# Sign convolutions and attention on one core: the final operations a chunk later, the weighting of the values in halves around the score tile, and six probability blocks summed by DMA

## The chip, the cores and the metric

The kernel runs on one core of one Trainium2 chip. The metric is the device time in microseconds (us) of one execution; the median of 3 runs is shown below. Lower is better. The output must agree with the reference.

## The reference, cut to what matters

Two layers follow each other on 32 images of 64 channels and 56 x 56 pixels. The first makes signs of the input, convolves, normalizes over the batch, does so a second time with other weights and adds the input. The second is an attention over the 3136 pixels of each image:

```python
def _L0_conv_ref(x, w_a, gamma_a, beta_a, w_b, gamma_b, beta_b):
    residual = x
    h = bin_conv3x3(x, w_a, stride=1)
    h = batch_norm(h, gamma_a, beta_a)
    h = bin_conv3x3(h, w_b, stride=1)
    h = batch_norm(h, gamma_b, beta_b)
    return residual + h

def _L1_conv_ref(x, Wq, bq, Wk, bk, Wv, bv, gamma):
    xf = x.reshape(b, c, n)
    q = jnp.einsum('oc,bcn->bon', Wq, xf) + bq[None, :, None]
    k = jnp.einsum('oc,bcn->bon', Wk, xf) + bk[None, :, None]
    v = jnp.einsum('oc,bcn->bon', Wv, xf) + bv[None, :, None]
    att = jax.nn.softmax(jnp.einsum('bcn,bcm->bnm', q, k), axis=-1)
    out = jnp.einsum('bcm,bnm->bcn', v, att)
    return gamma[0] * out.reshape(b, c, h, w) + x
```

## The kernel before

The first 420 us of the span do the two convolutions and what the attention needs first; the change does not touch them. The attention then goes through 16 pairs of images. A pair's 3136 queries are cut into 7 chunks of 448, its keys into 25 blocks of 128 (the last has 64), and a step is one block of keys against one chunk of queries: 7 x 25 = 175 steps for a pair, 2800 in all. Both images of a pair are done in every step.

In one step, TensorE computes the scores (`score`, L729, four matmuls of 64 x 64, bf16, 448 columns, side by side in the array) into one of three PSUM slots, the ring; ScalarE takes their exponential into `probs` in SBUF (L914). TensorE also computes one tile of scores in the other orientation (`tile`, L714), 46 steps ahead, of which VectorE takes the maximum over the keys (`reduce_tile`, L1019); the softmax's shift comes from these maxima. Last, TensorE multiplies the probabilities of 18 steps earlier with the values (`weigh`, L746, f32, which takes two passes per matmul: eight passes of 448 columns, four side by side) and adds them up in two PSUM banks. The order in a step is score, tile, weigh, then tasks.

Tasks use the ring's slots too: the sums of a chunk's probabilities (`z`, L701), the projection of new values (`v`, L683), of queries and keys (`unit`, L674), and the transposition of the shifts (`shift`, L689). Every use of a slot, in the order of the program (`TURNS`), waits until the use three turns earlier has been taken out by its engine (`free`). In steps with no task, a tile therefore waits for the exponential of the step before, and a score for the reduction of two steps before.

The sum of probabilities of a chunk: GpSimd adds up blocks 0 to 15 in SBUF (L589, 15 additions of 128 x 896 f32), and TensorE takes that sum and blocks 16 to 24 (10 sources, each for two images, two passes: 40 passes, four side by side) at lag 6, that is in step 5 of the next chunk (`Z_LAG`). ScalarE copies the result out (L898), SP sends it to DRAM and back in another shape (`z_to_dram` L461, `z_from_dram` L465), VectorE joins and inverts (`join` L1032, `invert` L1037), SP sends the inverse out and broadcasts it in (L471, L478).

The end of a chunk: after its last `weigh`, ScalarE copies one bank to `weighted` (L859), VectorE adds the other (`combine`, L1041), and the next chunk's first `weigh` waits for that. Six steps later VectorE multiplies with the inverse (`scale`, L1046), one step later it adds bias and image (`result`, L1051), after which SP stores the chunk (L484). These are the final operations; they stand on VectorE's queue between the reductions. `weighted` is a part of the tensor `sums`.

Other work that the change moves: ScalarE scales the next pair's convolution output chunk by chunk into the image buffer (`scale_conv`, L882, at `X2_STEPS`), and GpSimd adds the image to it by two accumulating DMAs per pair (`add_x`, L576, behind the additions in `X2_BEHIND`). The shifts and the queries and keys are split into three bf16 parts by ScalarE and GpSimd (L549 to L566, behind the additions in `UNIT_BEHIND` and `SHIFT_BEHIND`); SP writes the parts to DRAM and reads them back where they are used (L450, L454, L441). A shift's task is at `SHIFT_STEPS`, SP takes it out 9 steps later, and the first score of the chunk waits for it.

Each queue runs in the order in which the program was written, steps in order; within a step the order is that of the functions `body` of each engine.

## Time and profile before

| | |
|---|---|
| median of 3 runs | 4672.07 us (4670.31 to 4675.95) |
| the profiled execution | 4673.85 us |
| its span in the profile | 4672.1 us |
| first score of the first pair | 420.6 us |
| busy share of PE, DVE, ACT, POOL | 93%, 77%, 67%, 80% |
| DMA, mean over the span | 42 GB/s |

The profile is one execution, taken by the hardware profiler. PE is TensorE, PEld its weight loads, DVE VectorE, ACT ScalarE, POOL GpSimd, SP SyncE. L746 is line 746 of the kernel. A matmul's duration in a row includes its way through the array, so matmuls that follow each other overlap, and the distance of two starts tells more than a duration. In the views, "out<-in" are the names of the tensors written and read, with their shapes; the bracket at the end of a row is the idle time of the engine before it and what ended it.

### The profile page before, as it was taken

Reading aid. Unit: us, or ns where it says so; the run is one execution under the profiler, and the core shown is the slowest. Engines: PE = TensorE matmul, PEld = TensorE weight load, DVE = VectorE, ACT = ScalarE, POOL = GpSimd, SP = SyncE. Lnnn points to the kernel's source line nnn. Section 1 sums busy time; section 2 is a strip of 40 time slices with the busy share of each in tenths; the row PEclk is TensorE's granted clock in tenths of the full one; section 3 lists DMA queues with packets and bytes.
Section 4 is the critical chain, followed back from the end, with each engine's and each line's share of the span. In section 5 each row is a group of like instructions: output and inputs, shape, how many; then the busy total and the mean of one; then the engine's idle time right before and its main releaser. Section 6 shows DMA issues by size and latency. Waiting matters only on the chain.

```text
span 4672.1 us, 124111 instructions
## 1 busy us (share of the span) xinstructions
PE 4334.8 (93%) x53224; PEld 1680.0 (36%) x53224; DVE 3580.6 (77%) x3800; ACT 3147.0 (67%) x3914; POOL 3750.2 (80%) x2016
## 2 busy tenths in 40 slices
PE   7886999999999999999999999999999999999998
PEld 4552333333333333333333333333333333333333
DVE  3556787878878777878878787877878787887873
ACT  7873666666666666666666666666667666666665
POOL 0003888889888888889888888988888888988887
PEclk9996999999999999999999999999999999999999
DMA  9651201111111101111120111111110111111000
GB/s 257 167 164 29 43 14 38 27 35 32 35 30 24 40 17 38 27 35 30 29 36 16 39 25 39 27 35 30 28 37 14 38 27 35 32 28 30 16 14 18
DMA packets 172568, 195.73 MB, mean 42 GB/s; under 512 B 95120, under 2 KB 157680, under 8 KB 169840
## 3 DMA queue, kind: packets, MB, share of 16 engines
q1 hardware_dynamic: 167696, 163.69, 14.7%
q0 software_dynamic: 4320, 24.09, 3.0%
q8 instruction: 418, 6.85, 0.6%
q14 instruction: 134, 1.10, 0.1%
HBM read 110.64 MB, written 49.99 MB: 34 GB/s over the span
## 4 chain that ended last, share of the span: by engine, by line
PE 72%; DVE 13%; ACT 7%; issue 4%; DMA 3%; POOL 1%; SPq 0%; ACTq 0%; POOLq 0%; DVEq 0%
PE bank L746 36%; PE ring L714 12%; PE ring L729 10%; PE ring L701 9%; DVE maxes L1019 6%; DVE sums L1046 3%; DVE xbuf L1051 3%; ACT big L914 2%; PE ring L683 2%; DMA xbuf<-in_x 2%; ACT sums L799 1%; ACT qk L799 1%; ACT values L799 1%; PE ring L689 1%; ACT big L805 1%
## 5 line engine op out<-in xcount | busy, mean ns | idle before, releaser
L1019 DVE TENSOR_REDUCE maxes<-ring 128x2 f32<-128x896 f32 x2800 | 3024.9, 1090 | 814.7 <-PE ring L714 706.1
L589 POOL TENSOR_TENSOR sums<-sums,big 128x896 f32<-128x896 f32 x1568 | 3341.1, 2131 | 99.0 <-ACT big L914 0.5
L914 ACT ACTIVATE big<-ring 128x896 f32<-128x896 f32 (+1 forms) x2800 | 2560.4, 916 | 801.5 <-PE ring L729 755.9
L746 PE MATMUL bank<-big,values 64*64 64x448 f32 x22400 | 2595.2, 538 | 12.9 <-DVE sums L1041 12.9
L729 PE MATMUL ring<-qk 51*64 51x448 bf16 x11200 | 1029.3, 357 | 176.0 <-DVE maxes L1019 169.0
L714 PE MATMUL ring<-qk 48*64 48x448 bf16 x11200 | 1056.4, 368 | 60.0 <-DMA qk<-part_rows 25.9
L746 PEld LDWEIGHTS bank<-big,values 64*64 64x64 f32 x22400 | 806.2, 134 | 222.2 <-DVE sums L1041 35.1
L714 PEld LDWEIGHTS ring<-qk 48*64 48x64 bf16 x11200 | 320.4, 104 | 1073.6 <-ACT big L914 988.6
L729 PEld LDWEIGHTS ring<-qk 51*64 51x64 bf16 x11200 | 321.7, 104 | 1052.5 <-DVE maxes L1019 706.0
L701 PE MATMUL ring<-big,ones 128*32 128x448 f32 x4032 | 444.7, 542 | 0.0
L898 ACT ACTIVATE big<-ring 128x448 f32<-128x448 f32 x112 | 60.8, 543 | 461.6 <-PE ring L701 461.6
L533 POOL MEMSET qk<- 128x3200 bf16 x2 | 5.5, 2766 | 325.5 <-DVEq L1006 325.5
L589 POOL TENSOR_TENSOR sums<-big 128x896 f32<-128x896 f32 x112 | 233.9, 2088 | 17.1 <-ACT big L914 17.1
L561 POOL TENSOR_TENSOR shift_rest<-shift_rest,shift 8x128 f32<-8x128 f32 (+1 forms) x112 | 46.8, 417 | 242.8 <-ACT shift_rest L869 242.8
L969 DVE BATCH_NORM_STATS2 values<-big 128x6 f32<-128x448 f16 x160 | 88.2, 614 | 164.4 <-ACT big L805 164.3
L701 PEld LDWEIGHTS ring<-big,ones 128*32 128x32 f32 x4032 | 133.4, 110 | 221.6 <-issue 221.6
L566 POOL TENSOR_TENSOR shift<-shift_rest,shift 8x128 bf16<-8x128 f32 (+1 forms) x112 | 46.7, 417 | 206.3 <-ACT shift L874 206.3
L1051 DVE SCALAR_TENSOR_TENSOR xbuf<-sums,small,xbuf 128x448 f32<-128x448 f32 x112 | 169.2, 1511 | 0.1
L1046 DVE SCALAR_TENSOR_TENSOR sums<-sums,col,big 128x448 f32<-128x448 f32 x112 | 156.4, 1396 | 3.0 <-DMA big<-inverse_rows 2.9
L683 PEld LDWEIGHTS ring<-wv,xbuf 128*128 128x128 f32 (+1 forms) x800 | 99.3, 194 | 80.0 <-DVE maxes L1019 80.0
L683 PE MATMUL ring<-wv,xbuf 128*128 128x128 f32 (+1 forms) x800 | 122.0, 295 | 2.9 <-DVE maxes L1019 2.9
L891 ACT ACTIVATE values<-ring 128x512 f32<-128x512 f32 (+1 forms) x112 | 61.5, 549 | 87.0 <-PE ring L683 87.0
(88 smaller groups left out, 1562.6 us busy)
## 6 DMA issues: line engine op xcount, KB each, us to landing
xbuf<-in_x SPq DMA_DIRECT2D x17, 1568.0 KB, 11.2
big<-inverse_rows SPq DMA_DIRECT2D x224, 112.0 KB, 3.0
out<-xbuf SPq DMA_DIRECT2D x112, 224.0 KB, 2.0
xbuf<-in_x POOLq DMA_DIRECT2D x15, 896.0 KB, 7.8
conv_rows<-big SPq DMA_DIRECT2D x16, 784.0 KB, 5.6
big<-conv_rows SPq DMA_DIRECT2D x15, 784.0 KB, 4.4
xbuf<-in_x POOLq DMA_DIRECT2D x15, 672.0 KB, 8.3
qk<-part_rows SPq DMA_DIRECT2D x96, 98.0 KB
```

The lines of the kernel that those rows point to most:

```text
L589: nc.gpsimd.tensor_tensor(acc, sl[0] if n == 0 else acc, sl[-1], ALU.add).then_inc(pool_added, 1)
L683: m = nc.tensor.matmul(misc[0:rows, 128 * g:128 * g + 128], xbuf[:, par, 128 * j:128 * j + rows], wv[:, :], start=True, stop=True)
L701: m = nc.tensor.matmul(misc[32 * i:32 * i + 32, 0:CW], ones[:, 0:32], source[b], start=(k < 2), stop=(k >= len(sources) - 2))
L714: t = nc.tensor.matmul(ring[slot][h:h + 64, b, 0:CW], qT[parity(p)][lo:lo + TERM_ROWS, 128 * j + h:128 * j + h + 64], kT[parity(p)][lo:lo ...
L729: m = nc.tensor.matmul(ring[slot][h:h + 64, b, 0:CW], kT[par][lo:lo + SCORE_ROWS, 128 * j + h:128 * j + h + 64], qT[par][lo:lo + SCORE_ROW ...
L746: m = nc.tensor.matmul(banks[h][CH * b:CH * b + CH, 0:CW], v[parity(p)][keys, j, CH * b:CH * b + CH], probs[keys, j, b, :], start=(j == 0) ...
L799: nc.scalar.activation(signs[g % SIGN_SLOTS][lo:lo + CH, i, 1:1 + SIDE, 1:1 + SIDE], rows, ACT.Sign, bias=bias[lo:lo + CH], scale=part_sca ...
L914: nc.scalar.activation(slot(j, rows), ring[slot_of("score", p, s)][0:rows, :, 0:CW], ACT.Exp).then_inc(exp_done, 1)
L969: nc.vector.bn_stats(stats[:, n * CHUNKS + c, :], chunk(c))
L1019: nc.vector.tensor_reduce(maxes[0:rows, :, j, c], ring[slot][0:rows, :, 0:CW], AX, ALU.max).then_inc(reduced, 1)
L1046: nc.vector.scalar_tensor_tensor(weighted, weighted, C("gamma"), inv_z, ALU.mult, ALU.mult).then_inc(scaled, 1)
L1051: nc.vector.scalar_tensor_tensor(xs, weighted, S("gbv"), xs, ALU.add, ALU.add).then_inc(chunk_done, 1)
```

## The change

The final operations `scale` and `result` both move to lag 31 (`Z_LAG + 25`), which is the step in which TensorE does the next chunk's sums; `weighted` becomes a tensor of its own. `weigh` is split into two halves of 224 columns, one between `score` and `tile`, one after `tile`; a chunk's first `weigh`, which starts the banks, stays whole, in the first place. GpSimd now adds 14 blocks (13 additions), TensorE takes five (20 to 24), and six, in three pairs, are summed by DMA in two sums: SP copies blocks 4 and 5 into `sum_dma` at step 7, GpSimd issues an accumulating DMA of blocks 8 and 9 behind its addition number 5 (block 10) and one of blocks 13 and 14 behind number 9 (block 16). Each transfer is 896 KB and waits for the one before. The sums then have 8 sources, 32 passes. Steps and places of other work are shifted with it.

```diff
--- before.py
+++ after.py
@@ -43,14 +43,21 @@
 Z_OUT_LAG = Z_LAG + 2
 Z_SUM_LAG = Z_LAG + 9
 COMBINE_LAG = PV_LAG
-SCALE_LAG = PV_LAG + 6
-OUT_LAG = PV_LAG + 7
+
+SCALE_LAG = OUT_LAG = Z_LAG + 25
 TAIL = OUT_LAG + 6
 RING = 3
 
 
-PE_FIRST = 16
-POOL_BLOCKS = list(range(PE_FIRST))
+PE_FIRST = 20
+
+
+DMA_PAIRS = [(4, 5), (8, 9), (13, 14)]
+DMA_BLOCKS = [b for pair in DMA_PAIRS for b in pair]
+DMA_BEHIND = {5: 1, 9: 2}
+DMA_ADDS = len(DMA_PAIRS) - 1
+COPY_STEP = 7
+POOL_BLOCKS = [b for b in range(PE_FIRST) if b not in DMA_BLOCKS]
 POOL_OPS = [tuple(POOL_BLOCKS[:2])] + [(b,) for b in POOL_BLOCKS[2:]]
 POOL_ADDS = len(POOL_OPS)
 
@@ -63,8 +70,8 @@
 V_GROUPS = -(-BLOCKS // V_GROUP)
 
 
-X2_STEPS = [1, 3, 9, 11, 13, 15, 31]
-X2_BEHIND = [(0, 10, 0, 4), (1, 8, 4, 7)]
+X2_STEPS = [2, 8, 10, 12, 14, 16, 36]
+X2_BEHIND = [(0, 9, 0, 4), (1, 10, 4, 7)]
 
 
 UNIT_STEPS = [58, 83]
@@ -72,13 +79,13 @@
 SHIFT_STEPS = [-16, 7, 33, 53, 83, 108, 133]
 
 UNIT_MID, UNIT_OUT = 6, 13
-SHIFT_MID, SHIFT_OUT = 5, 9
+SHIFT_MID, SHIFT_OUT = 5, 10
 PARTS_STEP = UNIT_STEPS[-1] + UNIT_OUT + 2
 SPLITS = 3
 
 
-UNIT_BEHIND = [(1, 2, 5, 9), (1, 3, 5, 9)]
-SHIFT_BEHIND = [(1, 6, 4, 6), (0, 0, 3, 5), (0, 1, 4, 6), (0, 2, 1, 3), (0, 3, 4, 6), (0, 4, 4, 6), (0, 5, 4, 6)]
+UNIT_BEHIND = [(1, 2, 4, 7), (1, 3, 4, 7)]
+SHIFT_BEHIND = [(1, 6, 5, 7), (0, 0, 4, 6), (0, 1, 5, 7), (0, 2, 2, 5), (0, 3, 5, 7), (0, 4, 5, 7), (0, 5, 5, 7)]
 
 FIRST_V = [2, 6, 10, 14, 18, 22]
 FIRST_SHIFT = 29
@@ -191,7 +198,8 @@
         v = [values[:, PADDED * i:PADDED * (i + 1)].rearrange("p (a b) -> p a b", b=128) for i in range(2)]
         sums = sb("sums", [128, 2, 2, 2 * CW])
         sum_pool = sums[:, 1]
-        weighted = sums[:, 0, 0, 0:CW]
+        sum_dma = sums[:, 0]
+        weighted = sb("weighted", [128, CW])[:, :]
         parts = [sb(f"part{i}", [128, CW], bf16) for i in range(3)]
         unit_rest = sb("unit_rest", [128, CW])
         shift_rest = sb("shift_rest", [8, 128])
@@ -280,6 +288,8 @@
         exp_done = sem("exp_done")
         pv_done = sem("pv_done")
         pool_added = sem("pool_added")
+        dma_copied = sem("dma_copied")
+        dma_added = sem("dma_added")
         z_out = sem("z_out")
         z_in = sem("z_in")
         z_joined = sem("z_joined")
@@ -376,6 +386,11 @@
                 if at_pair >= 0 and 0 <= at_step and (at_pair == p or at_step < STEPS):
                     out += [(q, n) for k, q, n in tasks_at(at_pair, at_step) if k == kind]
             return out
+
+        def pair_of(n):
+
+            first, second = DMA_PAIRS[n]
+            return probs[:, first:second + 1:second - first, :, :].rearrange("p s b n -> p s (b n)")
 
         @block.sync
         def _(sp):
@@ -464,6 +479,14 @@
                 sp.wait_ge(z_out, at(p, 16 * CHUNKS, 16 * (c + 1)))
                 sp.dma_start(z_in4[:, :, :], z_dram.rearrange("s (p k) -> p s k", k=4)).then_inc(z_in, 16)
 
+            def copy_pair(p, c):
+
+                if c > 0 or not is_first(p):
+
+                    sp.wait_ge(z_ready, at(p, CHUNKS, c))
+                sp.wait_ge(exp_done, at(p, STEPS, c * BLOCKS + DMA_PAIRS[0][-1] + 1))
+                sp.dma_start(sum_dma, pair_of(0)).then_inc(dma_copied, 16)
+
             def inverse_to_dram(p, c):
                 sp.wait_ge(inverted, at(p, CHUNKS, c + 1))
                 if c > 0 or not is_first(p):
@@ -485,6 +508,8 @@
 
             def body(p, carry, prep):
                 for s in steps_of(prep):
+                    if s < STEPS and s % BLOCKS == COPY_STEP:
+                        copy_pair(p, s // BLOCKS)
                     if at_out := chunk_of(p, s, OUT_LAG + 1, carry):
                         store(*at_out)
                     if prep and s == X2_STEPS[-1] + 2 and p + 2 < PAIRS:
@@ -587,6 +612,14 @@
                         pool.wait_ge(exp_done, at(p, STEPS, c * BLOCKS + blocks[-1] + 1))
                         sl = [slot(b, 128) for b in blocks]
                         nc.gpsimd.tensor_tensor(acc, sl[0] if n == 0 else acc, sl[-1], ALU.add).then_inc(pool_added, 1)
+                        if n in DMA_BEHIND:
+                            k = DMA_BEHIND[n]
+
+                            pool.wait_ge(dma_copied, at(p, 16 * CHUNKS, 16 * (c + 1)))
+                            if k > 1 or c > 0 or not is_first(p):
+                                pool.wait_ge(dma_added, at(p, 16 * CHUNKS * DMA_ADDS, 16 * (c * DMA_ADDS + k - 1)))
+                            pool.wait_ge(exp_done, at(p, STEPS, c * BLOCKS + DMA_PAIRS[k][-1] + 1))
+                            nc.gpsimd.dma_start(sum_dma, pair_of(k), accum_op=ALU.add).then_inc(dma_added, 16)
                         for i, (chunk, behind, lo, hi) in enumerate(X2_BEHIND):
                             if (c, n) == (chunk, behind) and prep:
                                 add_x(nxt(p, 1), i, lo, hi)
@@ -691,7 +724,8 @@
                     a = acc_of(p, n)
                     pe.wait_ge(exp_done, at(p, STEPS, (n + 1) * BLOCKS))
                     pe.wait_ge(pool_added, at(p, CHUNKS * POOL_ADDS, (n + 1) * POOL_ADDS))
-                    added = [sum_pool[:, a]]
+                    pe.wait_ge(dma_added, at(p, 16 * CHUNKS * DMA_ADDS, 16 * (n + 1) * DMA_ADDS))
+                    added = [sum_pool[:, a], sum_dma[:, 0], sum_dma[:, 1]]
                     sources = [[acc[:, CW * b:CW * b + CW] for b in range(2)] for acc in added]
                     sources += [[probs[:, j, b, :] for b in range(2)] for j in range(PE_FIRST, BLOCKS)]
 
@@ -731,30 +765,39 @@
                                              qT[par][lo:lo + SCORE_ROWS, c * CW:(c + 1) * CW], start=True, stop=True)
                 m.then_inc(scores_ready, 1)
 
-            def weigh(p, s, last):
+            def weigh(p, s, last, part):
+
                 c, j = divmod(s, BLOCKS)
-                if j == 0 and (c > 0 or not is_first(p)):
+                if part == 0 and j == 0 and (c > 0 or not is_first(p)):
 
                     pe.wait_ge(combined, at(p, CHUNKS, c))
 
-                if last:
+                if last and part == 0:
                     pe.wait_ge(exp_done, at(p, STEPS, s + 1))
+
+                if j == 0 and part == 1:
+                    return
+                cols = slice(CW // 2 * part, CW // 2 * part + CW // 2) if j > 0 else slice(0, CW)
 
                 for h in range(2):
                     keys = slice(64 * h, 64 * h + 64)
                     for b in range(2):
-                        m = nc.tensor.matmul(banks[h][CH * b:CH * b + CH, 0:CW], v[parity(p)][keys, j, CH * b:CH * b + CH],
-                                             probs[keys, j, b, :], start=(j == 0), stop=(j == BLOCKS - 1))
-                m.then_inc(pv_done, 1)
+                        m = nc.tensor.matmul(banks[h][CH * b:CH * b + CH, cols], v[parity(p)][keys, j, CH * b:CH * b + CH],
+                                             probs[keys, j, b, cols], start=(j == 0), stop=(j == BLOCKS - 1 and part == 1))
+                if part == 1 or j == 0:
+                    m.then_inc(pv_done, 1)
 
             def body(p, carry, prep):
                 for s in steps_of(prep):
                     if s < STEPS:
                         score(p, s)
-                        if of_step := tile_of(p, s, prep):
-                            tile(*of_step)
-                    if (s >= PV_LAG or carry) and s - PV_LAG < STEPS:
-                        weigh(*back(p, s - PV_LAG), s >= STEPS)
+                    weighs = (s >= PV_LAG or carry) and s - PV_LAG < STEPS
+                    if weighs:
+                        weigh(*back(p, s - PV_LAG), s >= STEPS, 0)
+                    if s < STEPS and (of_step := tile_of(p, s, prep)):
+                        tile(*of_step)
+                    if weighs:
+                        weigh(*back(p, s - PV_LAG), s >= STEPS, 1)
                     for kind, q, n in tasks_at(p, s):
                         task(kind, q, n)
 
@@ -909,6 +952,11 @@
                     if j in POOL_BLOCKS:
                         n = [n for n, o in enumerate(POOL_OPS) if j in o][0]
                         act.wait_ge(pool_added, at(p, CHUNKS * POOL_ADDS, (c - 1) * POOL_ADDS + n + 1))
+                    elif j in DMA_PAIRS[0]:
+                        act.wait_ge(dma_copied, at(p, 16 * CHUNKS, 16 * c))
+                    elif j in DMA_BLOCKS:
+                        n = [n for n, o in enumerate(DMA_PAIRS) if j in o][0]
+                        act.wait_ge(dma_added, at(p, 16 * CHUNKS * DMA_ADDS, 16 * ((c - 1) * DMA_ADDS + n)))
                     elif j == PE_FIRST:
                         act.wait_ge(z_ready, at(p, CHUNKS, c))
                 nc.scalar.activation(slot(j, rows), ring[slot_of("score", p, s)][0:rows, :, 0:CW], ACT.Exp).then_inc(exp_done, 1)
```

## Rows read from the trace of the kernel before

**Rows 1.** The page: busy time by engine, and the last chain by line.

```profile
PE 4334.8 (93%) x53224; PEld 1680.0 (36%) x53224; DVE 3580.6 (77%) x3800; ACT 3147.0 (67%) x3914; POOL 3750.2 (80%) x2016
...
PE bank L746 36%; PE ring L714 12%; PE ring L729 10%; PE ring L701 9%; DVE maxes L1019 6%; DVE sums L1046 3%; DVE xbuf L1051 3%; ACT big L914 2%; PE ring L683 2%; DMA xbuf<-in_x 2%; ACT sums L799 1%; ACT qk L799 1%; ACT values L799 1%; PE ring L689 1%; ACT big L805 1%
```

**Rows 2.** The waits of PE: total us, times, longest.

```profile
PE ring L729 <- DVE maxes L1019: 169.0, 171, 1.6
```

**Rows 3.** Two lines of VectorE by source: ns min/median/max, first and last start.

```profile
L1046 DVE SCALAR_TENSOR_TENSOR sums<-sums,col,big x112: 685/1474/2587, 489.3 to 4668.2; 128x448 f32<-128x448 f32 x112
...
L1051 DVE SCALAR_TENSOR_TENSOR xbuf<-sums,small,xbuf x112: 685/1502/2401, 491.7 to 4668.9; 128x448 f32<-128x448 f32 x112
```

**Rows 4.** PE's timeline: start us, us, line, op, count, idle before.

```profile
2309.89 0.38 PE L729 MATMUL ring<-qk 51*64 51x448 bf16 x4 [1.59 <-DVE maxes L1019]
...
2437.24 0.36 PE L729 MATMUL ring<-qk 51*64 51x448 bf16 x4
...
2438.59 0.36 PE L729 MATMUL ring<-qk 51*64 51x448 bf16 x4
...
2443.66 0.36 PE L729 MATMUL ring<-qk 51*64 51x448 bf16 x4
...
2448.36 0.36 PE L729 MATMUL ring<-qk 51*64 51x448 bf16 x4
...
2461.47 0.36 PE L729 MATMUL ring<-qk 51*64 51x448 bf16 x4
...
2463.82 0.38 PE L729 MATMUL ring<-qk 51*64 51x448 bf16 x4 [1.03 <-DVE maxes L1019]
...
4609.74 0.37 PE L729 MATMUL ring<-qk 51*64 51x448 bf16 x4
...
4610.69 0.37 PE L729 MATMUL ring<-qk 51*64 51x448 bf16 x4
```

**Rows 5.** The last chain in order of time, 2446 to 2475 us.

```profile
2450.88 1.10 PE ring L683 x8
...
2468.72 3.90 PE ring L701 x40
```

**Rows 6.** VectorE's timeline, 2427 to 2474 us.

```profile
2451.53 0.62 DVE L1041 TENSOR_TENSOR sums<-bank,sums 128x448 f32<-128x448 f32 x1 [0.26 <-ACT sums L859]
...
2468.01 1.09 DVE L1019 TENSOR_REDUCE maxes<-ring 128x2 f32<-128x896 f32 x1
2473.18 1.09 DVE L1019 TENSOR_REDUCE maxes<-ring 128x2 f32<-128x896 f32 x1 [4.07 <-PE ring L714]
```

**Rows 7.** ScalarE's timeline, the exponential after the scores of 2443.66.

```profile
2444.07 0.92 ACT L914 ACTIVATE big<-ring 128x896 f32<-128x896 f32 x1 [0.23 <-PE ring L729]
```

**Rows 8.** GpSimd's timeline: an issue of a DMA, and four additions.

```profile
2303.19 0.88 POOL L576 DMA_DIRECT2D xbuf<-in_x  x1
...
2430.38 8.60 POOL L589 TENSOR_TENSOR sums<-sums,big 128x896 f32<-128x896 f32 x4
```

**Rows 9.** The page's DMA issues: KB each, median us from issue to landing.

```profile
xbuf<-in_x POOLq DMA_DIRECT2D x15, 896.0 KB, 7.8
...
big<-conv_rows SPq DMA_DIRECT2D x15, 784.0 KB, 4.4
```

**Rows 10.** GpSimd's DMA issues of line L576 by source.

```profile
DMA to landing us min/median/max: 6.8/8.0/9.3
```

**Rows 11.** SP's DMA issues of line L465 by source.

```profile
DMA to landing us min/median/max: 1.6/1.9/5.1
```

**Rows 12.** SP's DMA issues in order, chunks 0 and 1 of a pair.

```profile
2296.40 0.59 SPq L450 DMA_DIRECT2D shift_rows<-shift  x2
2297.91 0.56 SPq L454 DMA_DIRECT2D qk<-shift_rows  x2
...
2336.99 0.77 SPq L450 DMA_DIRECT2D shift_rows<-shift  x2
2344.36 0.56 SPq L454 DMA_DIRECT2D qk<-shift_rows  x2
```

## The prediction

> **What bounds the kernel now.** First the engine shares and the chain by line: TensorE is busy for 93% of the span, and the chain that ended last runs mostly over its lines (values L746 36%, tiles L714 12%, scores L729 10%, sums of the probabilities L701 9%), but 3% and 3% lie on VectorE's two final operations, L1046 and L1051 [rows 1]. Then TensorE's waits: the one large wait of the array is that of the scores for VectorE's reductions, 169.0 us in 171 waits [rows 2]. Next the source view of the two operations: they take 0.69 us at best, 1.47 and 1.50 in the median, up to 2.59 and 2.40 [rows 3]; with two inputs in SBUF they seem to stand behind a GpSimd addition. Last TensorE's timeline. Where no tile is made any more, a step takes 0.95 us (scores 0.19, values 0.75), so a step with a tile could take 0.95 + 0.19 = 1.14. In a quiet stretch four steps take 4.70, or 1.175 each; the second step after the sums takes 1.35; and a step hit by the final operations 2.35 (2461.47 to 2463.82), with waits of 1.03 to 1.59 shown [rows 4]. So the kernel is bound by TensorE's order of work plus waits that the three PSUM slots pass on to it.
>
> **The change, part by part.** The sum is made against the profiled execution, 4673.85 us, 1.8 above the median of 4672.07. 112 chunks run in all.
>
> *Final operations in the next sums' step.* Today they push reductions late in two steps of each chunk, and the slots hold the scores back. The array's wait is 169.0 us [rows 2], and each wait lengthens its step by some 0.15 more than it shows (1.18 over the pace against 1.03): 169 + 171 x 0.15 = 195. The chain's 3% + 3% (280 us) is the upper bound, one wait of 1.18 per chunk (132) the lower. I take 195, the whole. What hides the operations afterwards: VectorE idles 4.07 us under the sums [rows 6], some 3.3 when these get shorter. The medians add up to 2.98, the maxima to 4.99 [rows 3]; so most fit, some spill over: I charge 0.2 us per chunk, **+22** (0 to 190: the gain is lost at worst). `weighted` gets its own buffer, so nothing waits for it; the store is issued six steps later and stands ahead of the first copy on SP's queue, and the scaling that refills the same image buffer (5 steps later too) is moved with it, so a store has 5 steps to land there. Net: **-195** + 22.
>
> *Sums with 8 sources for 10.* 40 passes take 3.90 us in rounds of four [rows 5]; two rounds fewer save 0.78 x 112 = **-87**. The bounds are close, 0.75 to 0.78 per chunk.
>
> *Values in halves, the tile between.* A tile may start when the exponential of the step before is done. An exponential starts 0.41 us after its scores and takes 0.92 [rows 4, 7]; with 0.05 for the signal (estimate) it ends 1.38 after the scores began. The tile wants to start at 1.14 + 0.19 = 1.33: 0.05 too early, which is why steps alternate. With a half (0.38) ahead of it, it starts at 1.71, with 0.33 to spare. This removes 0.04 x 25 per chunk, the 0.2 after the sums, and most of the like waits behind ScalarE's other small operations: I take 1.3 x 112 = **-146** (0 to 1.5 x 112 = 168). The price: each step has two more rounds. A round of 448 bf16 columns takes 0.19 us, and a step of score and values 0.95 where its columns alone want 0.93 at 2.4 GHz (f32 twice two passes), so a round seems to cost some 3 ns beyond its columns; 2 x 24 x 112 x 3 ns = **+16**. The nearest short passes, the 128 columns of the value projection, take 1.10 us for eight [rows 5], 137 ns each; at the f32 rate of the sums (0.39 a round of 448 [rows 5], twice the bf16 round) they want some 107, so 30 ns are extra; they load twice as many weight columns, so I take the 3 ns and keep 30 ns (161 us) as the upper end. A rule speaks against this part: the Trainium skill, TensorEngine Tiling (Array Packing), Performance Considerations, says that each matmul carries about 60 cycles of overhead and warns against cutting a dimension that is already small; by it two more rounds a step would cost 2 x 25 ns x 24 x 112 = 134 us, an estimate from that page, and the sum would be some 118 us higher. The rows of 0.19 and 0.95 speak against it.
>
> The other side of the order: a reduction ends about 0.41 + 1.09 + 0.05 = 1.55 after its tile began, and the scores two steps on need it. They came 0.19 + 0.75 + 1.14 = 2.08 after the tile; now 0.19 + 0.38 + 1.14 = 1.71. The first values step of a chunk stays whole and ahead of its tile, so there it is 0.19 + 1.14 = 1.33: 0.22 of waiting. This step also waits for the combination of the two banks, which ends at 2452.15 [rows 6], and now has only the scores ahead of it, not scores and tile: 0.2 more. Together 0.42, with small operations of VectorE 0.45 x 112 = **+50** (0 to 80).
>
> *Six blocks added by DMA.* GpSimd does 13 additions for 15, at 2.15 us [rows 8], 4.3 us a chunk less, but it is off the path (busy 80% [rows 1]) and gets two issues of some 0.9 us [rows 8]. The three transfers of 896 KB form a chain. My timeline of a new chunk: six steps of 1.14 end at 6.85, the sums at 10.0; step 10, behind four steps and a shift's 0.4, starts at 15.0, its exponential ends at 16.3, and GpSimd has added block 10 at 18.4. The copy goes out at about 11 and must land before that; copies of 784 KB take 4.4 [rows 9], so it lands near 16. The first add goes at 18.4, the second behind block 16, four additions and some small work later, at 28.4; the next chunk starts at some 33.2, and its sums come at 40. An accumulating transfer of this size takes 7.8 us, at most 9.3 over all of them [rows 9, 10]: landings at 27 and 37, 3 us early. Cost at nothing; the cover is those 3 us. The two image adds of a pair go out behind the second add, on the same queue, and are wanted a chunk later: nothing. GpSimd's subtractions move behind later additions, about as far as ScalarE's and SP's parts of them: nothing of their own. What stands behind GpSimd's waits: the two subtractions of a shift, then the shift rows. What stands behind SP's wait for the copy: the sums' trip through DRAM (z_rows, z_in), VectorE's join at about 21.6, the inverse, and then the shift rows, which must be back by the next chunk's first scores. These small transfers slow down beside bulk ones: z_in lands after 1.6 us at best, 1.9 in the median and 5.1 at most [rows 11], and the time from the shift's way out to its way in is 1.51 us alone but 7.37 beside one of the image adds [rows 12]. By my timeline they just miss the second add: I charge 0.25 x 112 = **+28** (0 to 280, see below).
>
> Sum: -195 + 22 - 87 - 146 + 16 + 50 + 28 = -312; 4673.85 - 312 = 4362, and against the median **4360 us**, 6.7% less. With the small charges (22, 50 and 28) at zero it would be 4262; with half of what the two waits give (195 and 146) lost, 4532.
>
> **The rivals.**
> *Late shift rows* (0.13): the second trip falls under the add that GpSimd issues at 28.4. 5.9 us more [rows 12] less a slack of about 3 is 2.9 us, in six of seven chunks 96 x 2.9 = 278 at worst, half of it likely: 4500, still faster. For it: the gap of 7.37; against: it was also queued behind the inverse's rows, and shifts go out before that add.
> *Short passes are dear* (0.07): 30 ns a round [rows 5], 161 - 16 = 145 more, 4505. The Trainium skill's page named above gives nearly the same by its own figure, 4478. Against it stand the 0.95 us steps.
> *The DMA chain is too long* (0.07), the other side: both adds run one behind the other, so the sums come late by 19.6 + 2D - 40 us for a transfer time D over 10.2. The adds of before read one operand from HBM in pieces of 7 or 5 KB; these read both from SBUF in pieces of 3.5 KB. With D = 12 it is 3.6 us a chunk, 403 in all: 4763, slower by 2%; it breaks even at D = 11.6. The maximum of 9.3 [rows 10] speaks against it.
> *The join waits* (0.04): z_in, behind the copy and beside the first add, lands when that does, at 26 rather than 20, and VectorE stands still for some 4 us: 4360 + 448 = 4808. The first add can't start before the copy has landed and GpSimd is free, z_in can; so it should win by a microsecond. The Trainium skill, DMA: Bandwidth & Descriptors, Queues, rings and completion order, has each DMA engine take turns between queues and a queue's descriptors in ring order, which is the mechanism of this rival and of the late shift rows; the 5.1 and the 7.37 agree.
> *No change* (0.03): the waits only move from the slots' one side to the other, within 0.2% of before.
>
> **How the numbers follow.** Forecast 0.66, the others as given. Faster: 0.66 + 0.13 + 0.07 = 0.86; no change 0.03; slower 0.07 + 0.04 = 0.11. 0.2% (9 us) is about what a measurement here can tell from no change. The range goes from all small charges at zero (4265) over the late shift rows, the short passes and half of the waits' gain lost to 4540; it leaves out the two slow cases, no change and the worst of the shift rows, some 0.17.
>
> **What would show it.** Right: the wait of the scores for the reductions falls from 169 us to under 40; quiet steps of 1.14 to 1.15; the sums in 32 passes and 3.1 us; L1046 and L1051 under L701; TensorE busy for over 96% of the loop; adds landing after 7 to 9 us. Wrong: L701 waiting for a DMA; the join L1032 waiting for z_in; first scores of a chunk waiting for shift rows; a values half well above 0.38 us; reductions holding the scores back in every step, as their slack fell from 0.5 to 0.16.

## The result and the profile after

The changed kernel takes 4612.88 us in the median of four runs (4602.86 to 4620.74), the kernel before 4671.19 on the same chip (4669.84 to 4675.95): a ratio of 0.9872, interval 0.9849 to 0.9896. It is faster by 1.3%, where 6.7% was forecast. The profiled execution took 4607.45 us with a span of 4605.6; TensorE's mean granted clock in it is 0.963, for 0.981 before. Line numbers below are those of the changed kernel (tiles L748, scores L763, values L785, sums L735, exponential L962, reduction L1067, final operations L1094 and L1099).

First the page: GpSimd's additions, the chain by line, and the adding transfers. [rows 1]

```profile
L614 POOL TENSOR_TENSOR sums<-sums,big 128x896 f32<-128x896 f32 x1344 | 2859.2, 2127 | 449.3 <-ACT big L962 389.4
...
PE bank L785 30%; PE ring L763 9%; PE ring L748 8%; DMA qk<-shift_rows 8%; DMA inverse_rows<-z_sum 7%; PE ring L735 7%; DMA shift_rows<-shift 6%; DVE maxes L1067 5%; SPq L501 2%; DMA xbuf<-in_x 2%; ACT qk L842 1%; ACT sums L842 1%; DMA sums<-big 1%; ACT values L842 1%; PE ring L716 1%
...
sums<-big POOLq DMA_DIRECT2D x224, 896.0 KB, 7.3
```

The two final operations have left the chain. In their place stand three small transfers, all on SP's queue: the inverse's rows on their way out (7%) and the two trips of the shift rows (6% and 8%). Next the waits of TensorE's array and of its weight loads. [rows 2]

```profile
PE ring L763 <- DMA qk<-shift_rows: 218.4, 81, 7.1
...
PEld ring L763 <- DVE maxes L1067: 69.7, 142, 0.9
```

The scores' 169.0 us of waiting for reductions is gone from the array (2.4 us are left); 69.7 us stand before weight loads only. A wait for the shift rows is new: 218.4 us, 81 times. TensorE's timeline shows both sides. [rows 4, 5]

```profile
2569.67 0.36 PE L763 MATMUL ring<-qk 51*64 51x448 bf16 x4
2569.86 0.55 PE L785 MATMUL bank<-big,values 64*64 64x224 f32 x8
2570.24 0.36 PE L748 MATMUL ring<-qk 48*64 48x448 bf16 x4
...
2570.82 0.36 PE L763 MATMUL ring<-qk 51*64 51x448 bf16 x4
...
2583.49 0.55 PE L785 MATMUL bank<-big,values 64*64 64x224 f32 x8
2589.68 0.59 PE L763 MATMUL ring<-qk 51*64 51x448 bf16 x4 [5.64 <-DMA qk<-shift_rows]
...
2596.18 0.36 PE L763 MATMUL ring<-qk 51*64 51x448 bf16 x4
...
2600.14 1.32 PE L735 MATMUL ring<-sums,ones 128*32 128x448 f32 x10
...
2603.29 0.38 PE L763 MATMUL ring<-qk 51*64 51x448 bf16 x4
```

A quiet step takes 1.15 (2569.67 to 2570.82), the 32 passes of the sums 3.15 (2600.14 to 2603.29); both are as the prediction put them. But the chunk's first scores (2589.68) come 5.64 us late, and the three steps behind them take 6.50 us (to 2596.18) for 3.42. The view by stretches has the granted clock there at 0.57, near the lower of the two levels, 1.2 GHz (columns: stretch, us, PE, PEld, DVE, ACT, POOL busy, PE's granted clock):

```profile
2589.00:2597.00 8.00, 7.32 (x92) 4.50 (x96) 3.27 (x4) 3.16 (x4) 3.23 (x2) 0.57 0.01 2
```

So a late shift row is paid for twice, once by the wait and once by slow passes behind it. Over the kernel, a mean clock of 0.963 against 0.981 makes (0.981 - 0.963) / 0.5 x 4605.6 = 166 us more at the lower level, an estimate from the two means. The chain in order of time shows what was late:

```profile
2573.03 5.23 DMA inverse_rows<-z_sum
2578.81 0.59 SPq L501
2579.98 5.94 DMA shift_rows<-shift
2586.22 3.41 DMA qk<-shift_rows
```

And the timelines of SP and of GpSimd set what these three met. [rows 8, 12]

```profile
2573.03 0.32 SPq L494 DMA_DIRECT2D inverse_rows<-z_sum  x1
2578.28 1.12 SPq L501 DMA_DIRECT2D big<-inverse_rows  x2
2579.50 0.80 SPq L465 DMA_DIRECT2D shift_rows<-shift  x2
2585.94 1.22 SPq L469 DMA_DIRECT2D qk<-shift_rows  x2
```

```profile
2568.60 0.86 POOL L622 DMA_DIRECT2D sums<-big  x1
...
2578.62 0.89 POOL L622 DMA_DIRECT2D sums<-big  x1 [0.18 <-issue]
...
2581.26 1.21 POOL L601 DMA_DIRECT2D xbuf<-in_x  x1
```

SP takes its transfers in order. The inverse's rows (3.5 KB) go out beside the first add (issued at 2568.60) and take 5.25 us to the next issue; over all chunks they land after 3.9 us in the median, 1.7 before. The shift rows, which stand behind them, then start at 2579.50, just after the second add (2578.62): 6.44 us for the first trip, where 1.51 is the time alone [rows 12]. The second trip falls beside the image add of 2581.26 as well. This chunk is one of the two in seven with an image add. Counted from exponential to exponential, the chunk starts behind these two, the second and the third, are late by 4.95 and 5.93 us in the mean; that of the fourth is not late at all, the others by 1.07 to 1.75. So these two make 10.9 of the 16.0 us a pair.

Last VectorE in the sums' step, with the two final operations. [rows 3, 6]

```profile
2600.89 0.68 DVE L1094 SCALAR_TENSOR_TENSOR weighted<-weighted,col,big 128x448 f32<-128x448 f32 x1
2601.61 0.69 DVE L1099 SCALAR_TENSOR_TENSOR xbuf<-weighted,small,xbuf 128x448 f32<-128x448 f32 x1
2604.30 2.24 DVE L1067 TENSOR_REDUCE maxes<-ring 128x2 f32<-128x896 f32 x2 [2.01 <-PE ring L748]
```

They fit under the sums, and VectorE still idles 2.01 us there. This chunk is a quick one: over all 112 the first operation takes 1.81 us in the median, the second 0.69.

### The profile page after: what moved, and what is told of

Its sections match the earlier page's. It is cut to its first block, busy times and chain, and to the rows that moved or that the text cites. A ratio compares the mean times of both kernels' runs of the same rounds, so it can differ in the third digit from the quotient of the medians.

```text
span 4605.6 us, 165662 instructions
## 1 busy us (share of the span) xinstructions
PE 4222.2 (92%) x73832; PEld 2606.9 (57%) x73832; DVE 3540.3 (77%) x3800; ACT 3140.3 (68%) x3914; POOL 3390.8 (74%) x2016
## 3 DMA queue, kind: packets, MB, share of 16 engines
q0 software_dynamic: 36576, 229.62, 25.5%
## 4 chain that ended last, share of the span: by engine, by line
PE 58%; DMA 25%; DVE 6%; ACT 5%; SPq 4%; issue 1%; POOL 1%; POOLq 0%; ACTq 0%; DVEq 0%
PE bank L785 30%; PE ring L763 9%; PE ring L748 8%; DMA qk<-shift_rows 8%; DMA inverse_rows<-z_sum 7%; PE ring L735 7%; DMA shift_rows<-shift 6%; DVE maxes L1067 5%; SPq L501 2%; DMA xbuf<-in_x 2%; ACT qk L842 1%; ACT sums L842 1%; DMA sums<-big 1%; ACT values L842 1%; PE ring L716 1%
## 5 line engine op out<-in xcount | busy, mean ns | idle before, releaser
L1067 DVE TENSOR_REDUCE maxes<-ring 128x2 f32<-128x896 f32 x2800 | 3044.7, 1092 | 821.4 <-PE ring L748 726.3
L614 POOL TENSOR_TENSOR sums<-sums,big 128x896 f32<-128x896 f32 x1344 | 2859.2, 2127 | 449.3 <-ACT big L962 389.4
L785 PE MATMUL bank<-big,values 64*64 64x224 f32 (+1 forms) x43904 | 3108.7, 358 | 22.1 <-DVE weighted L1089 17.8
L962 ACT ACTIVATE big<-ring 128x896 f32<-128x896 f32 (+1 forms) x2800 | 2556.5, 915 | 833.4 <-PE ring L763 810.6
L785 PEld LDWEIGHTS bank<-big,values 64*64 64x64 f32 x43904 | 1603.8, 136 | 630.8 <-DVE weighted L1089 43.9
L763 PE MATMUL ring<-qk 51*64 51x448 bf16 x11200 | 1047.3, 362 | 226.6 <-DMA qk<-shift_rows 218.4
L748 PE MATMUL ring<-qk 48*64 48x448 bf16 x11200 | 1041.4, 360 | 45.9 <-DMA qk<-part_rows 25.7
L763 PEld LDWEIGHTS ring<-qk 51*64 51x64 bf16 x11200 | 325.9, 105 | 643.6 <-DMA qk<-shift_rows 251.4
L748 PEld LDWEIGHTS ring<-qk 48*64 48x64 bf16 x11200 | 330.6, 107 | 266.2 <-DVE maxes L1067 42.9
L735 PE MATMUL ring<-big,ones 128*32 128x448 f32 x2240 | 271.6, 539 | 0.0
L622 POOL DMA_DIRECT2D sums<-big x224 | 195.6, 873 | 20.8 <-DMA sums<-big 14.4
L735 PE MATMUL ring<-sums,ones 128*32 128x448 f32 x1344 | 190.1, 547 | 2.1 <-POOL sums L614 1.7
L1094 DVE SCALAR_TENSOR_TENSOR weighted<-weighted,col,big 128x448 f32<-128x448 f32 x112 | 170.1, 1519 | 9.6 <-DMA big<-inverse_rows 9.6
L735 PEld LDWEIGHTS ring<-big,ones 128*32 128x32 f32 x2240 | 84.6, 110 | 109.9 <-issue 109.9
L735 PEld LDWEIGHTS ring<-sums,ones 128*32 128x32 f32 x1344 | 43.9, 108 | 94.3 <-issue 57.4
```

What stands on the lines that cost most here:

```text
L614: nc.gpsimd.tensor_tensor(acc, sl[0] if n == 0 else acc, sl[-1], ALU.add).then_inc(pool_added, 1)
L622: nc.gpsimd.dma_start(sum_dma, pair_of(k), accum_op=ALU.add).then_inc(dma_added, 16)
L735: m = nc.tensor.matmul(misc[32 * i:32 * i + 32, 0:CW], ones[:, 0:32], source[b], start=(k < 2), stop=(k >= len(sources) - 2))
L748: t = nc.tensor.matmul(ring[slot][h:h + 64, b, 0:CW], qT[parity(p)][lo:lo + TERM_ROWS, 128 * j + h:128 * j + h + 64], kT[parity(p)][lo:lo ...
L763: m = nc.tensor.matmul(ring[slot][h:h + 64, b, 0:CW], kT[par][lo:lo + SCORE_ROWS, 128 * j + h:128 * j + h + 64], qT[par][lo:lo + SCORE_ROW ...
L785: m = nc.tensor.matmul(banks[h][CH * b:CH * b + CH, cols], v[parity(p)][keys, j, CH * b:CH * b + CH], probs[keys, j, b, cols], start=(j == ...
```

## The experiments

The theory is that the whole of the missing gain lies in the shift rows, late by SP's order and by the adds. The rivals are the parts themselves (one gives less than it was expected to) and GpSimd.

**The shift rows ahead of the inverse on SP's queue.**

```diff
-                    if at_z := chunk_of(p, s, Z_SUM_LAG + 2, carry):
+                    if at_z := chunk_of(p, s, Z_SUM_LAG + 6, carry):
                         inverse_to_dram(*at_z)
-                    if at_z := chunk_of(p, s, Z_SUM_LAG + 3, carry):
+                    if at_z := chunk_of(p, s, Z_SUM_LAG + 7, carry):
                         inverse_from_dram(*at_z)
```

> Theory A (the shift rows stand behind the inverse on SP's queue and so come under GpSimd's second add): with the inverse's two transfers four steps later on SP's queue, behind the shift rows, the wait of the scores for the shift rows falls from 218 us to under 40, the clock stays up, and the time is 4300 to 4380 us. Rival B (bulk transfers slow the small ones wherever they stand): the trip now meets the first add instead of the second, the wait stays over 150 us and the time over 4550. Rival C (the inverse is late then): VectorE's final operation L1094 waits for inverse_rows by 1 us or more a chunk, 4450 or more.

Measured: 4348.61 us, ratio 0.9312 (0.9297 to 0.9328), 264 us less than the change as made. TensorE no longer waits for shift rows, and the mean clock is back at 0.982. SP's timeline of one chunk:

```profile
2400.81 1.33 SPq L465 DMA_DIRECT2D shift_rows<-shift  x2
2405.01 0.56 SPq L469 DMA_DIRECT2D qk<-shift_rows  x2
2405.66 0.32 SPq L494 DMA_DIRECT2D inverse_rows<-z_sum  x1
```

The first trip still takes 4.2 us, beside the first add (issued at 2397.65), but the second is issued at 2405.01, before the second add goes out at 2407.12. Only the order on SP was changed, and it gives back 264 us.

**No adding transfers at all.** The two adds and the waits for them are taken out, so that blocks 8, 9, 13 and 14 are missing from the sums of the probabilities (1e-6 is added to the sums); SP's order is the change's, and SP's copy stays.

```diff
-                            nc.gpsimd.dma_start(sum_dma, pair_of(k), accum_op=ALU.add).then_inc(dma_added, 16)
```

> The two accumulating DMAs and the waits for them are left out, so blocks 8, 9, 13 and 14 are missing from the sums of probabilities, and 1e-6 is added to the sums; the rest is the changed kernel. Theory A and rival B: small transfers land as before the change, scores wait for shift rows by under 20 us, 4290 to 4340 us. Rival D (the loss is in TensorE's new order or its clock, not in the transfers): over 4500.

Measured: 4284.64 us, 0.9178 (0.9165 to 0.9192). Without the adds the old order of SP does no harm: the scores wait for shift rows 5.0 us in all. The image adds are in this run too, so alone they do no such harm; what they do beside the second add no run shows apart. Of the 64 us by which this run is faster than the one before, some 54 lie in the fifth chunk of each pair, which takes 33.9 us here and 37.3 there; the experiments on GpSimd and on the part rows come back to it.

**The change without the sums by DMA** (sums as before: GpSimd adds sixteen blocks, TensorE takes ten sources; the places of GpSimd's small work go back with them).

```diff
-PE_FIRST = 20
+PE_FIRST = 16
...
-POOL_BLOCKS = [b for b in range(PE_FIRST) if b not in DMA_BLOCKS]
+POOL_BLOCKS = list(range(PE_FIRST))
```

> The final operations and the halves of the change with the sums of the kernel before (GpSimd 16 blocks, TensorE nine, no transfer). Theory A: two more rounds of 0.39 a chunk than the second experiment, 87 us, and no late shift rows: 4380 to 4430 us, so faster than the changed kernel. Rival E (GpSimd with 15 additions, 32.3 us and small work in a chunk of 34.7, becomes the bound): TensorE's sums wait for GpSimd, 4450 to 4550. Rival D: over 4550.

Measured: 4381.65 us, 0.9383 (0.9367 to 0.9399). Two of the three parts alone give 287 us, so the third, as it was placed, costs 231. GpSimd, back at 15 additions a chunk, holds little up: TensorE's sums wait for it twice, 6.7 us in all.

**The final operations alone.**

```diff
-SCALE_LAG = PV_LAG + 6
-OUT_LAG = PV_LAG + 7
+SCALE_LAG = OUT_LAG = Z_LAG + 25
...
-X2_STEPS = [1, 3, 9, 11, 13, 15, 31]
-X2_BEHIND = [(0, 10, 0, 4), (1, 8, 4, 7)]
+X2_STEPS = [2, 8, 10, 12, 14, 16, 36]
+X2_BEHIND = [(0, 10, 0, 4), (1, 9, 4, 7)]
```

> The final operations of the change alone (scale and result in the next sums' step, image scaling moved with them), all else as before. The term of the forecast: 195 us less, 4470 to 4490; the wait of the scores for the reductions falls from 169 us to under 30. If half of the operations spilled over the sums: 4570.

Measured: 4447.56 us, 0.9527 (0.9512 to 0.9541): 221 us less. The scores' wait for reductions on the array falls from 169.0 to 2.1 us; the steps still alternate between 1.14 and 1.21.

**The halves alone.**

```diff
-                    if (s >= PV_LAG or carry) and s - PV_LAG < STEPS:
-                        weigh(*back(p, s - PV_LAG), s >= STEPS)
+                    if weighs:
+                        weigh(*back(p, s - PV_LAG), s >= STEPS, 0)
+                    if s < STEPS and (of_step := tile_of(p, s, prep)):
+                        tile(*of_step)
+                    if weighs:
+                        weigh(*back(p, s - PV_LAG), s >= STEPS, 1)
```

> The values in halves around the tile, alone; sums and final operations as before. The terms of the forecast: -146 + 16 + 50, so 4590 us, with the reductions still late behind the final operations. As the changed order leaves the scores less slack for a reduction (0.16 us for 0.5), the wait of the scores for the reductions may grow: above 220 us of wait the gain is gone and the time 4650 or more.

Measured: 4733.51 us, 1.0136 (1.0121 to 1.0151): 60 us slower, past either value expected. The waits, VectorE's timeline and TensorE's after it:

```profile
PE ring L729 <- DVE maxes L1028: 210.6, 204, 2.0
```

```profile
2437.12 1.27 DVE L1055 SCALAR_TENSOR_TENSOR sums<-sums,col,big 128x448 f32<-128x448 f32 x1
2438.32 1.08 DVE L1028 TENSOR_REDUCE maxes<-ring 128x2 f32<-128x896 f32 x1
2439.32 1.50 DVE L1060 SCALAR_TENSOR_TENSOR xbuf<-sums,small,xbuf 128x448 f32<-128x448 f32 x1
```

```profile
2441.87 0.56 PE L729 MATMUL ring<-qk 51*64 51x448 bf16 x4 [1.09 <-DVE maxes L1028]
2442.21 0.97 PE L751 MATMUL bank<-big,values 64*64 64x224 f32 x8
```

Quiet steps take 1.14 here too. But where the two final operations (1.27 and 1.50) stand between reductions, the scores wait longer than in the old order (210.6 us for 169.0). That fits the smaller slack a reduction has before its scores in the new one, 0.16 us for 0.5 by the prediction's sum. Behind the wait the group of passes of a half takes 0.97 for 0.55. The mean clock is 0.960 for 0.981, by the same estimate some 200 us more at the lower level. So the halves pay only where VectorE is on time: with the final operations moved they give 4447.56 - 4381.65 = 66 us.

**The sums by DMA alone** (the old order of the values, the final operations where they were).

```diff
-SCALE_LAG = OUT_LAG = Z_LAG + 25
+SCALE_LAG = PV_LAG + 6
+OUT_LAG = PV_LAG + 7
...
-            def weigh(p, s, last, part):
+            def weigh(p, s, last):
```

> The sums by DMA alone; TensorE's order and the final operations as before. Theory A: the shift rows come late here too, but a chunk is 3 us longer, so less: the two rounds give 87, late shift rows and the clock take most of it, 4600 to 4720 us, with 50 to 200 us of scores waiting for shift rows. Rival: the DMA sums are harmless at this pace, 4585 and under 20 us of such waits.

Measured: 4572.24 us, 0.9793 (0.9777 to 0.981), 101 us less. The waits of TensorE:

```profile
PE ring L764 <- DMA qk<-shift_rows: 97.5, 61, 6.1
PE ring L764 <- DVE maxes L1059: 66.7, 85, 2.5
```

That is below both times expected. The late shift rows are here as well, but with half the wait, and the wait for reductions fell by 102 us beside them. Two causes are likely and were not tried: in slower chunks the rows have more time, and the first final operation, L1086 here, takes 0.85 us in the median where it took 1.47 before [rows 3]. The same fault cost more in the kernel whose other waits are gone.

**GpSimd's subtractions ahead of its issue.** On top of the new order of SP, the two subtractions of a shift (and of the next pair's parts) come before the DMA issue of the same place in GpSimd's loop.

```diff
+                        for k, (d, chunk, once, twice) in enumerate(SHIFT_BEHIND):
+                            if (c, n) in ((chunk, once), (chunk, twice)) and p + d < PAIRS:
+                                shift_part(nxt(p, d), k, n == twice)
                         if n in DMA_BEHIND:
```

> The first experiment (inverse behind the shift rows on SP's queue), and on GpSimd the subtractions of shifts, queries and keys ahead of the DMA issues that stand behind the same addition. The fifth chunk of each pair, where the first add waits 4 us for a copy that is behind the query and key rows on SP's queue, no longer holds ScalarE's step: that chunk falls from 37.3 to about 34, 40 to 50 us in all: 4295 to 4315 us. If ScalarE is held by something else there, 4348 as the first.

Measured: 4334.74 us, 0.9281 (0.9268 to 0.9295), the fastest version that computes the whole. It is 14 us under the order of SP alone, between the two values expected; a subtraction no longer stands behind GpSimd's wait for the copy, but the fifth chunk is still at 36.7 us where the first takes 34.2. SP's timeline there, then GpSimd's and VectorE's:

```profile
2018.86 6.46 SPq L456 DMA_DIRECT2D qk<-part_rows  x14
2025.36 0.36 SPq L507 DMA_DIRECT2D out<-xbuf  x1
2025.82 0.53 SPq L488 DMA_DIRECT2D sums<-big  x1
```

```profile
2037.15 0.89 POOL L628 DMA_DIRECT2D sums<-big  x1 [4.05 <-DMA sums<-big]
```

```profile
2038.80 0.17 DVE L1080 TENSOR_REDUCE z_sum<-z_in 112x8 f32<-112x16 f32 x1 [1.80 <-DMA z_in<-z_rows]
```

The copy goes out right behind fourteen transfers of part rows and lands some 11 us later; GpSimd's add waits for it, and VectorE's join for `z_in` behind it, with the reductions queued behind the join.

**The second add in four parts**, once by partitions, once by columns, in the change as made (the waits count the parts).

```diff
+                            for lo in range(0, 128, 128 // ADD_PIECES[k]):
+                                rows = slice(lo, lo + 128 // ADD_PIECES[k])
+                                nc.gpsimd.dma_start(sum_dma[rows], pair_of(k)[rows], accum_op=ALU.add).then_inc(dma_added, 16)
```

> The changed kernel with the second add of each chunk issued in four DMAs of 32 partitions, all else the same. Theory A1 (a small transfer waits until the accumulating DMA that is under way on its engine has done all of its packets, 4.4 us): it now gets in between the quarters, the wait of the scores for shift rows falls from 218 us to 60 to 120, and the time to 4400 to 4500. Rival A2 (small and large packets take turns one by one, the delay is that of the shared engines): no change, 200 us and 4600, or worse by GpSimd's three further issues.

Measured: 4922.95 us, 1.0548 (1.0527 to 1.0569), 310 us slower than the change as made. Its wait and its row of GpSimd's queue (packets, MB, share of sixteen engines):

```profile
PE ring L766 <- DMA qk<-shift_rows: 386.4, 73, 13.0
...
q0 software_dynamic: 41952, 229.64, 31.8%
```

The same row of the changed kernel:

```profile
q0 software_dynamic: 36576, 229.62, 25.5%
```

The same bytes, cut by partitions, keep the DMA engines busy for 31.8% of a longer span instead of 25.5%; a packet of 7 KB on that queue took 785 ns for 582 on average. So the test changed the add itself, not only its cut. The cut by columns replaces the slices:

```diff
+                            for lo in range(0, 2 * CW, 2 * CW // ADD_PIECES[k]):
+                                cols = slice(lo, lo + 2 * CW // ADD_PIECES[k])
+                                nc.gpsimd.dma_start(sum_dma[:, :, cols], pair_of(k)[:, :, cols], accum_op=ALU.add).then_inc(dma_added, 16)
```

> The changed kernel with the second add in four transfers of all 128 partitions and a quarter of the columns each, where the cut by partitions took 4923 us and its large packets 785 ns for 582. If the small transfers get their turn between packets, shorter packets let them through: the wait for shift rows falls under 100 us and the time under 4500. If they wait until all that GpSimd has queued ahead of them is through, the wait stays at 200 us or more and the time at 4600 to 4700; if more and smaller packets also make the add itself longer, as the cut by partitions did, 4700 to 4950.

Measured: 4407.08 us, 0.9436 (0.9421 to 0.9451), 206 us less than with one transfer.

```profile
q0 software_dynamic: 142304, 229.64, 30.8%
```

```profile
  PE ring L766: 4.0, 9
```

The wait of the array for the shift rows (second fence, the view by tile) falls from 218.4 to 4.0 us with SP's old order, and although the adding queue is busier than with one transfer. So the small transfers get through beside an add in short packets: the shift rows go out beside it as before. By the Trainium skill, DMA: Bandwidth & Descriptors, Queues, rings and completion order, a DMA engine takes turns between queues and drains a group of descriptors of one before it goes to the next. These 218.4 and 4.0 us agree; the cut by partitions does not bear on it, as its packets were slower. To the better order 58 us are left. TensorE's sums wait 25.2 us for GpSimd's additions here, and an issue on GpSimd takes 1.70 us in the median for 0.88; whether that is the whole of it is not shown.

**The second add held back until the shift rows have landed.**

```diff
+                            if k == 2 and (c < CHUNKS - 1 or prep):
+                                pool.wait_ge(shift_ready, at(p, 32 * CHUNKS, 32 * (c + 2)))
```

> The changed kernel (4612.9 us), with SP's order as it is there, but GpSimd issues the second add only when the shift rows of the next chunk have landed. If the leg from DRAM to the operand is late because it falls under the second add, the wait of the scores for the shift rows (218 us) falls under 60 and the time to 4370 to 4430, with the sums some us later at worst in a few chunks. If it is late because SP reaches it late, whatever GpSimd issues then (the inverse's rows ahead of it, beside the first add), the wait stays over 150 us and the time over 4530. If holding the second add makes the sums late, the sums L735 wait for the adding DMA, and the time is over 4500 with no wait for shift rows.

Measured: 4433.99 us, 0.9498 (0.9482 to 0.9514): 179 us less than the change as made. GpSimd's wait, and SP's timeline of one chunk:

```profile
POOL sums L624 <- DMA qk<-shift_rows: 217.3, 57, 7.2
```

```profile
2382.70 0.77 SPq L465 DMA_DIRECT2D shift_rows<-shift  x2
2384.81 0.56 SPq L469 DMA_DIRECT2D qk<-shift_rows  x2
```

SP's order is the old one, the shift rows start about as late as before, and yet the first trip takes 2.11 us instead of 6.44, and the scores wait 1.1 us in all. The trip is slow because of what GpSimd issues there, the second add and, in two chunks of seven, the image add, which is held back behind it. To the better order 85 us are left. The likeliest cause is GpSimd, which now stands still for those 217.3 us: TensorE's sums wait 15.9 us for its additions, ScalarE's parts of the shifts 75.0 us for its subtractions, and the tiles 52.6 us for late exponentials. No run takes these waits away.

**The part rows 24 and 12 steps later**, on top of the fastest version.

```diff
-PARTS_STEP = UNIT_STEPS[-1] + UNIT_OUT + 2
+PARTS_STEP = UNIT_STEPS[-1] + UNIT_OUT + 26
```

> The kernel with the shift rows ahead of the inverse and the subtractions ahead of GpSimd's issue took 4334.7 us; its fifth chunk takes 36.7 us where the first takes 34.2. There the copy stands on SP behind the fourteen transfers of the next pair's part rows (6.5 us of issue), GpSimd waits 4.05 us for it, and the join waits 1.8 us for z_in. Here these fourteen transfers go out 24 steps later, behind the shift rows and the inverse's rows of that chunk. If they are what holds that chunk up, it falls to 34 to 34.5 and the time by 35 to 45 us, to 4290 to 4300. Rival: the fifth chunk is held by its own small work (tiles of the projection, a part of values), then it stays at 36.5 and the time at 4335; or the part rows now hold up the sixth chunk's copy and the loss only moves, 4330 or more.

Measured: 4464.71 us, 0.9561 (0.9543 to 0.9578).

```profile
PE ring L748 <- DMA qk<-part_rows: 144.7, 16, 25.9
```

The fifth chunk falls to 34.1 us as expected, but the sixth grows to 44.8: the next pair's tiles wait for these rows. One of the 16 waits, the 25.9 us of the first pair, stands in the changed kernel too (25.7 us); the other fifteen make 118.8 us, some 7.9 each. With 14 in place of 26:

> Issued 24 steps later the part rows let the fifth chunk run at 34.1 us a chunk, and came too late themselves: the first tiles of the next pair waited 144.7 us for them in fifteen pairs, some 9 us each, and the sixth chunk grew to 44.8 us. Here the same fourteen transfers go out 12 steps later than in the kernel with the subtractions first (4334.7 us), behind the copy and the sums' trip of the fifth chunk and ahead of its shift rows: twelve steps of 1.14 us are 13.7 us earlier than in the last kernel, more than the 9 us missed. If the part rows only have to leave the copy alone and land by the first tiles, every chunk takes 33.9 to 35.7 us and the time is 4285 to 4300. If they now hold the shift rows up that stand behind them on SP, the scores of the sixth chunk wait for shift rows, and the time is 4340 or more.

Measured: 4348.65 us, 0.9313 (0.9298 to 0.9329). The part rows are in time, and the shift rows behind them are not:

```profile
PE ring L763 <- DMA qk<-shift_rows: 33.1, 13, 3.4
```

The fifth chunk stays at 36.5, now by the wait at its end, for the first scores of the sixth. The loss moves along SP's queue; no place among the three tried frees it.

## Why the prediction was wrong

The direction held; the time lies outside the range. Step by step:

- *Final operations*, -195 + 22: alone they gave -221. The mechanism held; the spill of 22 did not show, as the scores wait 2.1 us in all for reductions in that run and 2.4 in the change.
- *Halves*, -146 + 16, with part of the +50: 66 us when the final operations are moved. A quiet step takes 1.14, and two halves of 0.38 take what one block of 0.75 took; so the price of a short pass held, and not the rival of dear passes. By the Trainium skill, TensorEngine Tiling (Array Packing), Performance Considerations, each matmul carries some 60 cycles of overhead. These steps of 1.14 don't show it. The two parts together were charged with -195 + 22 - 146 + 16 + 50 = -253 and gave -287. The charges aren't separate, though: the halves alone cost 60. The text named the reductions' smaller slack (0.16 for 0.5), but only as a sign of error, and not as what makes the two parts hang together.
- *Sums by DMA*, -87, and the chain of transfers at nothing: the sums lost 0.75 us a chunk (5.30 to 4.55 from exponential to exponential), 84 us. The adds, in packets of 7 KB and not of 3.5, land after 7.3 us, and one sum waited for them, 0.4 us, so that rival did not come. But with SP's order changed this part gives only 4381.65 - 4348.61 = 33 us. Six chunks of a pair gain; the fifth loses, 34.7 to 37.3 us: its copy stands behind the part rows on SP, GpSimd waits for the copy, and the join for `z_in`. Without the adds the same order costs nothing (33.9), so the part rows and the adds do it together. The text had one timeline for all chunks, with the copy landing near 16; the waiting join came in one chunk of seven.
- *Late shift rows*, **+28**: this is the step that failed. It measured 264 us (4612.88 - 4348.61), with the sign of error that the text had named, a chunk's first scores waiting for shift rows. The text had the trips "just miss the second add". Its timeline went by the exponential's and GpSimd's times and gave the inverse's rows, ahead on SP, no time of their own. They land after 3.9 us instead of 1.7, beside the first add, and so the shift rows start as the second add is issued. The rival of the late shift rows had the mechanism and a worst case of 278, but half of it as its time (4500), and a chance of 0.13 on the argument that the shifts go out before that add. It also had no clock: the passes behind a late row run at the lower level (0.57 granted in the stretch above).
- *Image adds*, "wanted a chunk later: nothing": they are not waited for, but the second trip meets them, and the two chunk starts behind them make 10.9 of the 16.0 us a pair. So this zero missed as well; its share apart from the second add's is open.

With SP's order changed the time is 4348.61, and 4334.74 with GpSimd's too, near the 4360 of the forecast. That is in part luck: two misses offset each other, as the first two parts gave 34 us more than charged and the sums by DMA 54 less (33 for 87).

What the part rows cost in the fifth chunk is some 2.5 us a pair, 40 us in all: it takes 36.7 us with them ahead of the copy and 34.1 with them 24 steps later, and 33.9 without the adds. Still open is where on SP's queue they hold nothing up, and why the add cut by partitions has slower packets.

## What to carry to other kernels

Before bulk transfers are put on the DMA engines, list every small transfer with a reader that waits, and follow each through its queue with the duration it has *beside* the bulk, not alone: the ones ahead of it on the same queue slow down first and push it under the next transfer. Then put the small ones that are wanted soonest first, or cut the bulk into short packets. And test an edit of three parts in parts: here one of them is a loss alone and a gain behind another, so a sum of separate gains is no forecast.

## What was not expected of the hardware

An add of 896 KB between two buffers of SBUF lands after 7.3 us, a copy of the same size after 4.1 (both medians of the page), and beside one a transfer of 3.5 KB takes 3.9 us in the median for 1.7. Cut by columns into shorter packets it lets small transfers through; cut by partitions it gets slower itself. And behind a wait of 5.6 us of the array the next three steps ran at the lower granted clock and lost 3.1 us, so the price of that wait was some half as much again.
